# Later issue of value and output weights, and an earlier place for the key fold and the queries, in a perceiver block

**Trace summary.** How to read it: one execution, slowest core, us unless ns; L and a number is a source line. 1 busy time by engine, 2 the same in 40 slices (tenths; PEclk the granted TensorE clock), 3 DMA queues, 4 the chain that set the end, 5 groups by cost and what they waited for, 6 DMA issues and landing times.

```text
span 57.5 us, 1296 instructions
## 1 busy us (share of the span) xinstructions
PE 49.0 (85%) x490; PEld 34.8 (60%) x495; DVE 34.4 (60%) x115; ACT 25.9 (45%) x64; POOL 9.7 (17%) x18
## 2 busy tenths in 40 slices
PE   0999999918999999999996998999999999978300
PEld 0332697907898598557683896639637678726100
DVE  3089928451894719893993159998261256995420
ACT  0821116114244145974500167699431298279320
POOL 1047677000000000000009300070000006003000
PEclk9999999999999999999999999999999999999999
DMA  0599999899999997589999850000000000000001
GB/s 0 137 224 381 349 328 369 200 279 312 379 419 419 430 414 286 195 270 231 194 285 424 359 204 34 0 11 0 0 0 0 0 0 0 11 0 6 0 0 46
DMA packets 3799, 10.34 MB, mean 180 GB/s; under 512 B 784, under 2 KB 1616, under 8 KB 3408
## 3 DMA queue, kind: packets, MB, share of 16 engines
q1 hardware_dynamic: 3472, 9.36, 48.5%
q0 software_dynamic: 240, 0.82, 4.7%
q10 hardware_dynamic: 80, 0.07, 0.4%
HBM read 10.18 MB, written 0.07 MB: 178 GB/s over the span
## 4 chain that ended last, share of the span: by engine, by line
PE 50%; DVE 16%; DMA 12%; issue 7%; ACT 5%; POOL 4%; POOLq 1%; DVEq 0%
DMA keys<-in_ctx,kidxu 9%; PE bank L686 7%; PE bank L874 4%; PE bank L800 3%; PE bank L617 3%; PE bank L666 3%; PE bank L758 3%; DMA seg<-in_seg 3%; PE bank L657 3%; PE bank L789 2%; DVE qstate L1215 2%; PE bank L855 2%; PE bank L695 2%; POOL keys L383 2%; PE bank L889 2%
## 5 line engine op out<-in xcount | busy, mean ns | idle before, releaser
L617 PE MATMUL bank<-idle 128*128 128x512 bf16 x31 | 10.3, 461 | 1.6 <-DVE idle L957 1.4
L617 PEld LDWEIGHTS bank<-idle 128*128 128x128 bf16 x36 | 3.8, 112 | 5.6 <-issue 2.5
L383 POOL DMA_INDIRECT keys<-in_ctx,kidxu x5 | 4.9, 989 | 4.5 <-DVE kidxu L967 3.1
L424 POOL TENSOR_SCALAR woc<-gla,womean 128x256 f32<-128x256 f32 x2 | 1.8, 922 | 20.1 <-DVE womean L1093 20.1
L686 PE MATMUL bank<-wo,uv 128*64 128x256 f32 x32 | 4.3, 389 | 0.0
L916 PE MATMUL bank<-expert,xm3t 128*64 128x256 f32 (+1 forms) x40 | 3.7, 339 | 0.0
L916 PEld LDWEIGHTS bank<-expert,xm3t 128*64 128x64 f32 x40 | 3.0, 136 | 0.5
L646 PE MATMUL bank<-c,keys 128*128 128x128 f32 x10 | 2.0, 290 | 1.3 <-DMA keys<-in_ctx,kidxu 1.3
L637 PE MATMUL bank<-uqk 128*96 128x64 f32 x32 | 3.2, 246 | 0.0
L637 PEld LDWEIGHTS bank<-uqk 128*96 128x96 f32 x32 | 3.1, 165 | 0.1
L657 PE MATMUL bank<-c,kt_in 128*128 128x128 f32 x20 | 3.0, 287 | 0.1
(11 more groups left out here) (191 smaller groups left out, 102.9 us busy)
## 6 DMA issues: line engine op xcount, KB each, us to landing
wo<-in_wo SPq DMA_DIRECT2D x4, 512.0 KB, 7.8
expert<-in_expert SPq DMA_DIRECT2D x2, 1024.0 KB, 15.6
uqk<-in_uqk SPq DMA_DIRECT2D x4, 320.0 KB, 3.8
gla<-in_gla SPq DMA_DIRECT2D x1, 1040.0 KB, 11.9
uv<-in_uv SPq DMA_DIRECT2D x1, 512.0 KB, 5.6
expert_b<-in_expert_b SPq DMA_DIRECT2D x2, 256.0 KB, 11.0
c<-in_c SPq DMA_DIRECT2D x1, 400.0 KB, 4.6
qr<-in_qr SPq DMA_DIRECT2D x1, 384.0 KB, 5.4
```

Source lines behind the costliest of these rows:

```text
L383: pool.indirect_dma_start(out=keys[:, g, :], out_offset=None, in_=ctx_in, in_offset=bass.IndirectOffsetOnAxis(ap=kidxu[:, g:g + 1], axis=0 ...
L617: pe.matmul(psum[:], idle[:, 0:P], idle[:], start=True, stop=True)
```

**Timings so far.**

| | us |
|---|---|
| median of 3 runs (lowest, highest) | 59.78 (59.23, 59.8) |
| time of the profiled execution | 59.23 |
| its span in the profile | 57.5 |
| TensorE matmul busy | 49.0 (85%) |
| TensorE weight load busy | 34.8 (60%) |
| VectorE busy | 34.4 (60%) |
| ScalarE busy | 25.9 (45%) |
| GpSimd busy | 9.7 (17%) |
| moved by DMA | 10.34 MB, mean 180 GB/s |

**Task.**

```python
x = x + xattn(layernorm(x), ctx_2048, ids)   # the change acts here
x = x + gla(layernorm(x)); x = x + moe(layernorm(x))
# xattn: 16 heads of 128, rotary part of 64
kv_c = kv @ W_kvc                            # 256 -> 64
q_c = q @ W_dq                               # 256 -> 96
q_nope = (q_c @ W_uq) by head; q_rope = rope(q_c @ W_qr) by head
k_nope = (kv_c @ W_uk) by head; v = (kv_c @ W_uv) by head
k_rope = rope(kv_c @ W_kr)
scores = (q_nope . k_nope + q_rope . k_rope) / sqrt(128 + 64)
attn = softmax(scores where ids - 8 <= key <= ids)
out = (attn . v) @ W_o
```

**Change tried.** SyncE waits for the third key group before it issues `uv`, and for the fourth before it issues `wo` and everything behind it. On TensorE, the last quarter of `fold_uk` moves ahead of the transposes of the fourth key group; the one dummy matmul named `kv1` is gone; the first half of the queries moves ahead of the projection of key part 1, the second half ahead of that of part 2; and the first quarter of `fold_uv` moves ahead of the last transposes of compressed keys. On ScalarE the copy of the first half of the queries moves ahead of the copy of part 1's compressed keys.

```diff
--- before.py
+++ after.py
@@ -98,7 +98,7 @@
 
 
 
-DUMMIES = dict(xn1=10, xn1t=1, fold2=1, kv1=1, x1h=1, xm2t=1, qstate=6, og=8, ogt=1,
+DUMMIES = dict(xn1=10, xn1t=1, fold2=1, x1h=1, xm2t=1, qstate=6, og=8, ogt=1,
                xm3t=2, comb=4)
 
 
@@ -350,7 +350,9 @@
             sp.wait_ge(landed_uqk[2], 16)
             load(qr[0:QC, :], qr_in, landed["qr"])
             sp.wait_ge(landed_uqk[3], 16)
+            sp.wait_ge(landed_key[2], 16)
             load(uv[:].rearrange("p h n -> p (h n)"), uv_in, landed["uv"])
+            sp.wait_ge(landed_key[3], 16)
             n = H * D // WO_PARTS
             for i in range(WO_PARTS):
                 load(wo[:].rearrange("p h n -> p (h n)")[:, i * n:(i + 1) * n],
@@ -500,12 +502,12 @@
             rows_transposed(0)
             kv_c_by_key(0)
             rows_transposed(1)
-            kv_c_by_key(1)
-            rows_transposed(2)
             act.wait_ge(done["qt_ps"], 1)
             act.copy(qt[:, :, 0:HP, :].rearrange("p c h q -> p h c q"),
                      bank[6][:].rearrange("p (h c q) -> p h c q", h=HP, q=QPC)).then_inc(
                 done["qt_act"], 1)
+            kv_c_by_key(1)
+            rows_transposed(2)
             kv_c_by_key(2)
             act.wait_ge(done["kt_ps"], 1)
             act.copy(kt[:, 0:256], bank[3][:, 0:256]).then_inc(done["kt_act"], 1)
@@ -728,23 +730,22 @@
             pe.wait_ge(done["wkk"], 2)
             project_keys(0)
             transpose_keys(2)
+            fold_uk(3)
             transpose_keys(3)
-            fold_uk(3)
-            keep_clock("kv1", bank[7])
             pe.wait_ge(done["aq_act"], 1)
+            pe.wait_ge(landed["qr"], 16)
+            queries(0)
             project_keys(1)
             transpose_keys(4)
-            pe.wait_ge(landed["qr"], 16)
-            queries(0)
+            pe.wait_ge(done["aq_dve"], 1)
+            queries(HP)
             project_keys(2)
             transpose_kr(0, 3)
             transpose_kr(1, 4)
-            pe.wait_ge(done["aq_dve"], 1)
-            queries(HP)
-            transpose_kr(2, 0)
             pe.wait_ge(landed["uv"], 16)
             pe.wait_ge(done["qt_act"], 1)
             fold_uv(0)
+            transpose_kr(2, 0)
 
             pe.wait_ge(done["qt_dve"], 1)
             for c in range(NCH):
```

**Effect.** Run time went up by 0.95%.

| | before | after |
|---|---|---|
| median of 12 runs each, us | 59.41 | 59.62 |
| lowest to highest, us | 58.49 to 62.71 | 59.12 to 59.95 |
| time of the profiled execution, us | 59.23 | 59.55 |
| its span, us | 57.5 | 57.9 |
| start of the score matmuls, us | 20.06 | 20.47 |

The ratio of after to before is 1.0095, with a 95% interval of 1.0056 to 1.0134. Ratios compare undisturbed executions alone, so they need not follow the medians, and the second one is no firm gain either: over all executions listed there as undisturbed, six of each kernel, the means are 58.94 us after and 58.93 before. The two intervals exclude each other: whether the change costs or gains some tenths of a per cent stays open.

The account below looks back on a forecast made before the run. The gathers were taken to bound the kernel where the change acts, TensorE waiting for the fourth key group. 59.78 us less 0.8 to 0.9, from scores starting earlier, gave 58.9 us, with 58.1 to 59.9 eight times in ten.

Parts of the forecast that it names:

- late issue: Value weights about a microsecond later, output weights later still; fourth key group expected 0.5 to 1 us earlier, near 12.3.
- forecast gain of 0.8 to 0.9 us: Score matmuls start near 19.3, about 0.8 us earlier, and this reaches the end: 59.78 less 0.8 to 0.9.
- The step that failed: Ahead of the first queries on TensorE: query weights estimated to land near 13.5 instead of 14.6, scores near 19.3.
- case on the other side: Query weights land no earlier, at 14.6; TensorE waits, scores start at 20.4, 0.3 us later, time 60.1 us.
- count of work from the first query to the scores: On TensorE, the same work stands between first queries and scores, only in another order: 5.8 us.
- two things that can gain: Fold of 0.81 us moved into TensorE's wait, one dummy gone; later value weights, fourth group 0.5 to 1 us earlier.
- No wait for the output weights: Output weights lose up to two microseconds of head start; first quarter wanted only near 18, so no loss counted.

Follow-up runs that it names:

- the second one: Ratio of the whole change, timed again on another chip, to the kernel before: 0.9925 (0.9867 to 0.9984), medians 59.37 us against 59.54.

**Why the forecast of a gain was wrong.**

**What sets the time.** The score matmuls need queries and keys, and everything behind their start took 37.4 us in the trace before and in those of the change (37.3 to 37.5 us in every trace but one, whose clock fell behind that start), so their start decides. Before, it was the landing of the fourth key group: transposes at 13.06, scores 7.00 us later at 20.06. After, it is the landing of the query weights: TensorE waits 1.83 us for them, begins the queries at 14.59 and the scores 5.88 us later, at 20.47; in a trace of the same kernel on a second chip it waits 0.98 us and the times are 14.21 and 20.09. Without that wait, and with the 6.23 us that a run of the new order without the late issue needed from the fourth group's transposes (12.37 and 12.79) to the scores, they would have begun near 18.6 and 19.0, an estimate from these traces. One wait was exchanged for another that ends at about the same point. That is the main cause of the outcome, 59.62 us against 59.41 in one comparison and 59.37 against 59.54 in the other. It is read from two traces of the changed kernel; no run that took the wait away brought the forecast gain of 0.8 to 0.9 us back.

**The step that failed.** The prediction said that the query weights, freed of the value weights beside them, would land near 13.5 instead of 14.6; with 5.8 us of work behind that, its scores at 19.3 and its whole gain rested on this landing. They landed near 14.45 (issued at 9.33, 5.1 to land) and, on the second chip, near 14.1 (9.28 and 4.8): 0.2 to 0.5 us sooner, not 1.1. Their issue waits for the third quarter of the key weights, which the change does not move, so 13.5 needed a landing in 4.2 us. In seven traces with that wait in place and the value weights issued 1.5 to 2.9 us behind them, they took 4.6 to 5.9 us, against 5.4 before with the value weights 0.9 us behind. So no effect of holding back the load behind them stands out of the spread. The Trainium skill, page "DMA: Bandwidth & Descriptors", section "Queues, rings and completion order", says that each DMA engine consumes the descriptors of one queue in ring order; that no effect stands out agrees with it, since by that rule the descriptors of the load behind are taken up after theirs. The prediction's case on the other side, weights at 14.6 and scores at 20.4, is what the first trace showed. That 59.62 us lies within the forecast range of 58.1 to 59.9 is no support for a gain: the kernel before took 59.41 us beside it, not the 59.78 from which the forecast was counted.

**What held.** The count of work from the first query to the scores was right: 5.8 us forecast, 5.88 us in both traces of the change. So was the order's worth where the weights are there. In a run of the new order without the late issue, whose query weights came in time, the scores began 6.23 us after the fourth group, 0.77 us sooner than the 7.00 us before. Over its ten executions that kernel was all the same not faster (59.61 us against 59.60, ratio 1.0073, 0.9952 to 1.0193).

**The fold.** The prediction named 0.81 us of fold moved into a wait as one of two things that can gain. By itself it gained almost nothing. In the old order the fold filled the time in which ScalarE copies the transposed keys; with the fold moved away and the queries put back behind the projection, TensorE stood 0.77 us for that copy, and the scores began 6.85 us after the fourth group, against 7.00. The gain of 0.77 us was seen only with the queries in that place, and they are what needed the late weights.

**The late issue.** The prediction had the fourth group land 0.5 to 1 us earlier. With both of SyncE's waits in, it was there by 11.81 and 12.76 in the traces of the whole change, but at 13.3 to 13.7 in three variants, against 13.06 before and 13.5 in the new order without the waits. In those three the fourth gather took 5.2 to 5.6 us to land, against 5.1 before. The spread between executions is as large as the effect looked for, so a gain from it is neither shown nor refuted. No wait for the output weights appeared in either trace of the whole change, as forecast; issuing them at once moved the median by 0.11 us. But they were covered by the wait ahead of them: with the queries moved back TensorE waited 0.67 us for them, and with early query weights 2.00 us.

**Why early query weights did not bring the gain back.** With the query weights issued about 2 us earlier and the output weights at once, the new order ran without either wait, 6.24 us from group to scores, and still took 59.93 us against 59.91 (ratio 1.0056, 0.9966 to 1.0146). In its trace the fourth group came only at 14.80: the five gathers took 6.1 us to land in the median, against 4.4 before. The Trainium skill, "DMA: Bandwidth & Descriptors", section "Queues, rings and completion order", says that a DMA engine takes turns between its queues; gathers that land later beside loads in another queue fit that. That the early query weights are the cause is not shown: in two other traces with these early the gathers took 4.9 and 4.8 us in the median, and in one without it 5.3. In the old order early query weights gained nothing either (60.64 us against 59.91, ratio 1.0063, 0.9975 to 1.015).

**What stays open.** The sign of the whole change, within 1%; whether the new order can gain at all here; and what sets the landing of the fourth group, 11.81 at the latest in one trace and 14.80 in another. With output weights at once and the queries moved back the kernel took 59.10 us against 59.54 (ratio 0.9918, 0.9866 to 0.997), but the whole change had nearly the same ratio on that chip.

**What to carry to other kernels.**

Before work is moved into a wait, look up when the operands of whatever then comes first will land: here the wait that went only uncovered the next, and moving work that had been filling a wait uncovered that one. Holding back a load did not visibly speed the one ahead of it in its queue here (4.6 to 5.9 us to land, against 5.4), and bringing a load forward did not bring the gain, as what came next, a key group or the output weights, was then late.

**What the runs showed of the hardware.**

The granted clock of TensorE fell from 2.4 GHz (1.00) to 1.2 GHz (0.50) behind idle time well inside the kernel in two traced executions. After a gap of 2.00 us it was 1.00 up to 21 us, 0.75 in the next microsecond and 0.50 from 22 to 28 us, and the score matmuls took 3.54 us instead of 2.00. In another execution two gaps of 0.86 and 0.54 us, with 0.44 us of work between them, came before a fall to 0.50, and a projection that takes 1.16 us at the full clock took 2.08. The gap of 1.83 us in the first trace of the change and one of 1.93 us in the kernel before with the late issue alone brought no fall: the clock stayed 1.00 up to 55 us. So the length of one gap alone does not tell. The gathers' landing is uneven: their medians per trace ran from 3.9 us (the whole change, 4.6 in its second trace) to 6.1 us (query weights early, output weights at once).
